# Two graph aggregations: a list of (tile, block) visits over 70 whole blocks in place of blocks padded for each node tile

## The chip, the cores and the metric

The kernel runs on one core of a Trainium2 chip. The metric is the device time in microseconds of one execution; the median of three runs is given. PE is TensorE, DVE VectorE, ACT ScalarE, POOL GpSimd, SP SyncE. The rows below come from one profiled execution of the kernel before.

## The reference, cut

A small graph network on 3125 nodes of 256 features. Its 53125 edges are sorted by destination. Four layers follow each other, each added to x; the first and the third are the aggregations that the change touches:

```python
def L0_gnn(x, src, dst, edge_attr):            # attention over incoming edges
    h = x @ Wn.T + bn
    a = leaky_relu(sum((h[src] + edge_attr @ We.T + be) * attn, -1), 0.01)
    a = exp(a - segment_max(a, dst)[dst])
    a = a / (segment_sum(a, dst)[dst] + 1e-16)
    return relu(segment_sum(h[src] * a[:, None], dst))

def L1_gnn(x, src, dst, edge_weight):          # a sparse matrix, rows src, columns dst
    h = segment_sum(edge_weight[:, None] * (x @ W)[dst], src) + bias
    return relu(batchnorm(h))

x = x + L0_gnn(layernorm(x), ...)
x = x + mixture_of_8_experts(layernorm(x))
x = x + L1_gnn(layernorm(x), ...)
x = x + gated_mixture_of_4_experts(layernorm(x))   # with its own graph of 32768 edges
```

## The kernel before

Nodes lie in NT = 25 tiles of 128, edges in NC = 416 chunks of 128. BG = 6 chunks are a block. The stages run one behind the other, with barriers between them: `emit_setup` loads inputs and makes constants; a layernorm and projection writes the node table to DRAM; `emit_sort_edges` sorts the last layer's graph; `emit_edge_scores` gives every edge its score, ranks the edges by source tile and fills `rec` with records; `emit_aggregate` "a0" is the first aggregation. The first experts ("f0") follow, beside which POOL scatters the edge records to DRAM, from where they come back ordered by source tile; then another projection, `emit_aggregate` "a1", the batch norm and the last layer.

`emit_aggregate` works tile by tile. For each chunk POOL gathers the 128 table rows that the chunk's index column names (an indirect DMA, L589), a [128 x 128] matrix of weights has in row e and column n the weight of edge e if its node is node n of the tile, else zero, and PE multiplies the two and adds into one PSUM bank for the tile (L619), between an opening (L612) and a closing matmul (L623) by zeros. Matmuls are float32 and stand as two instructions each in the trace. Six slots of indices, rows and weights, one per chunk of a block, are used again and again: ACT copies chunk i's index column into slot i when the matmul of slot i in the block before is done (`put_indices`, L574), POOL waits for that copy before it gathers, PE waits for the gather and the weights.

In a0 blocks are chosen for each tile, so a block at the border of two tiles is gathered for both. `S.ranges`, made at the end of `emit_setup` out of a POOL reduction (L189) and a chain of small DVE steps (L247 to L277), has for each tile its number of blocks and its first chunk. DVE scans each tile's blocks for the largest score of each node (`scan`, two tiles ahead), PE and DVE turn and spread the maxima (`find_max`, `negate_max`, `spread_max`, `keep_max`), DVE writes the negated maximum or a huge negative number for each edge and node (`mask_blocks`, L684 and L723), and ACT makes the weights as exponentials of [128 x 128] (L786). `finish_tile` divides by the sum of the weights (the 257th column), takes the positive part and adds to x, tile by tile beside other work. In a1 the records of each source tile are padded to whole blocks (`S.eranges`, at most 95 blocks), DVE makes each chunk's weights in one step (L658) when the chunk's slot is free, and adds the bias to the closed tile (L661).

The order of work around the change is that of the program on each engine's queue, with semaphore waits written by hand.

Of the kernel before, what the change touches and what calls it, by code (L numbers as in the profile page):

```python
# [11 lines left out]
ALU = mybir.AluOpType  # L12
ACT = mybir.ActivationFunctionType
AX = mybir.AxisListType
# [14 lines left out]
RING = 4  # L29
KB = -(-NC // BG) + 1  # L30
# [17 lines left out]
EBLOCKS = NC // BG + 1 + NT  # L48
ES = EBLOCKS * BG
PACK = 512  # L50
# [101 lines left out]
def emit_setup(nc, S, A):  # L152
# [3 lines left out]
    made, loaded, tables, wide, prods, dve1, cols, small = (sem("su_" + n) for n in (  # L156
        "made", "loaded", "tables", "wide", "prods", "dve1", "cols", "small"))
    laned = sem("su_laned")
    with ExitStack() as ctx:
# [9 lines left out]
        span = sb("span", [P, 2, NC], F32)  # L169
        spanmax = sb("spanmax", [P, 2, NC], F32)  # L170
        has = sb("has", [P, 2, NC], F32)
        key = sb("key", [P, 2, NC], F32)
        ends = sb("ends", [P, 2], F32)
        cnt = sb("cnt", [P, 2], F32)
        starts = sb("starts", [P, KB], F32)
        word = sb("word", [P, NT], F32)
# [5 lines left out]
        @block.gpsimd  # L182
        def _(pool):
            nc.gpsimd.iota(S.iota[:], [[1, NP]], base=0, channel_multiplier=0,
                           allow_small_or_imprecise_dtypes=True).then_inc(made, 1)
            nc.gpsimd.iota(S.lane[:], [[1, 1]], base=0, channel_multiplier=1,
                           allow_small_or_imprecise_dtypes=True).then_inc(made, 1)
            pool.wait_ge(tables, 2)
            nc.gpsimd.partition_all_reduce(spanmax[:].rearrange("p a c -> p (a c)"),  # L189
                                           span[:].rearrange("p a c -> p (a c)"), P, bass.bass_isa.ReduceOp.max).then_inc(wide, 1)  # L190

        @block.sync
        def _(sp):
            for dst, src in ((dsti[:], A["dst_pc"]), (S.src[:], A["src_pc"]), (spj[:], A["src_pj"]),
# [6 lines left out]
                             (S.ew[:], A["ew_pc"])):  # L201
# [4 lines left out]
            sp.wait_ge(loaded, 16 * 13)  # L206

        @block.vector
        def _(v):
# [3 lines left out]
            nc.vector.tensor_scalar(S.tri[:], S.iota[:, 0:P], S.lane[:, 0:1], None, ALU.is_gt)  # L213
            nc.vector.tensor_copy(S.iotab[:], S.iota[:, 0:P])
# [5 lines left out]
            v.wait_ge(loaded, 16 * 12)  # L220
            nc.vector.tensor_scalar(tilei[:], dsti[:], 7, None, ALU.logical_shift_right)
            nc.vector.tensor_copy(S.dstf[:], dsti[:])
            v.drain()
            nc.vector.tensor_copy(span[:, 0, :], tilei[:, 0:NC])
            v.drain()
            nc.vector.tensor_scalar(span[:, 1, :], span[:, 0, :], -1.0, None, ALU.mult)
            v.drain().then_inc(tables, 2)

# [17 lines left out]
            v.wait_ge(wide, 1)  # L246
            nc.vector.tensor_scalar(has[:, 0, :], spanmax[:, 0, :], S.lane[:, 0:1], None, ALU.is_ge)  # L247
            nc.vector.tensor_scalar(has[:, 1, :], spanmax[:, 1, :], -1.0, S.lane[:, 0:1], ALU.mult, ALU.is_le)
            nc.vector.tensor_scalar(key[:, 0, :], S.iota[:, 0:NC], 1.0, None, ALU.add)
            nc.vector.tensor_scalar(key[:, 1, :], S.iota[:, 0:NC], -1.0, float(NC), ALU.mult, ALU.add)  # L250
            v.drain()
            nc.vector.tensor_tensor(has[:, 0, :], has[:, 0, :], has[:, 1, :], ALU.mult)
            v.drain()
            nc.vector.tensor_tensor(key[:], key[:], has[:, 0, :].unsqueeze(1).to_broadcast([P, 2, NC]), ALU.mult)
            v.drain()
            nc.vector.tensor_reduce(ends[:], key[:], AX.X, ALU.max)
            v.drain()

            nc.vector.tensor_scalar(starts[:], S.iota[:, 0:KB], float(BG), None, ALU.mult)
            nc.vector.tensor_scalar(cnt[:, 1:2], ends[:, 1:2], -1.0, float(NC), ALU.mult, ALU.add)  # L260
            v.drain()
            nc.vector.tensor_scalar(cnt[:, 1:2], cnt[:, 1:2], float(NC - BG), None, ALU.min)
            v.drain()
            nc.vector.tensor_tensor(cnt[:, 0:1], ends[:, 0:1], cnt[:, 1:2], ALU.subtract)
            v.drain()
            nc.vector.tensor_scalar(starts[:], starts[:], cnt[:, 0:1], None, ALU.is_lt)
            v.drain()
            nc.vector.tensor_reduce(cnt[:, 0:1], starts[:], AX.X, ALU.add)
            v.drain()
            nc.vector.tensor_scalar(cnt[:, 0:1], cnt[:, 0:1], 2.0, None, ALU.max)  # L270
            v.drain().then_inc(cols, 1)
            v.wait_ge(small, 1)
            nc.vector.tensor_scalar(word[0:1, :], ps[0:1, 8 + 1:8 + 1 + NT], float(PACK), None, ALU.mult)
            v.drain()
            nc.vector.tensor_tensor(word[0:1, :], word[0:1, :], ps[0:1, 8 + 32:8 + 32 + NT], ALU.add)
            v.drain()
            nc.vector.tensor_copy(S.ranges[0:1, :], word[0:1, :])  # L277
# [3 lines left out]
        def _(pe):  # L281
# [7 lines left out]
            for k in range(KD):  # L289
                ins = nc.tensor.matmul(ps[:, 3:4], attn_wide[:, k, :], bsum[:, k:k + 1],  # L290
                                       start=(k == 0), stop=(k == KD - 1))
            ins.then_inc(prods, 1)
            pe.wait_ge(cols, 1)
# [1544 lines left out]
```

## Time and profile before

| | us |
|---|---|
| median of 3 runs | 3793.25 (3787.13 to 3795.55) |
| profiled execution | 3808.61 |
| its span, first to last instruction | 3806.8 |
| POOL busy, a0 gathers (462) | 475.2 |
| POOL idle before them | 293.9 |
| POOL busy, a1 gathers (444) | 422.0 |
| POOL idle before them | 316.8 |
| PE busy, a0 / a1 matmuls | 443.5 / 421.9 |

Over the whole span PE is busy 70%, POOL 50%, DVE 40%, ACT 20%. These are means over stages with different limits; what a change in one stage is worth has to be read from the stretch of that stage.

### The profile page before, as it was taken

How to read it: one execution, taken by the hardware profiler on the slowest of the kernel's cores; microseconds unless marked ns; L12 is line 12 of the kernel's file. 1: busy time of each engine (PE TensorE's matmuls, PEld its weight loads, DVE VectorE, ACT ScalarE, POOL GpSimd, SP SyncE). 2: the span in 40 equal slices, each digit the busy share in tenths (PEclk: the TensorE clock that was granted, in tenths of full speed). 3: DMA queues.
4: the chain of work that ended last, by engine and by line, in shares of the span. 5: the costliest groups of instructions: out<-in, count | busy, mean ns of one | idle time of the engine just before them, and what ended most of it. 6: DMA issues, size and time to landing. Idle time of an engine off the chain costs nothing. (4 is left out here: it accounts for less than half of the span.)

```text
span 3806.8 us, 45291 instructions
## 1 busy us (share of the span) xinstructions
PE 2663.7 (70%) x10550; PEld 1805.0 (47%) x10551; DVE 1516.9 (40%) x2973; ACT 761.4 (20%) x2605; POOL 1901.0 (50%) x1926
## 2 busy tenths in 40 slices
PE   3249688477777665889989996676767746988900
PEld 2225588233333334667667675333333335666600
DVE  5774555666666653122222223222222242101175
ACT  1126000133333332212222221111111112221200
POOL 0000666366666661666666662566666602666602
PEclk9555555566666665999999998657666666999955
DMA  2012333133333331100000001333333301110001
GB/s 74 27 35 70 135 144 140 50 85 88 86 85 89 84 82 21 33 12 12 12 12 12 14 1 33 86 89 92 90 88 90 92 13 35 19 20 8 8 37 37
DMA packets 124781, 213.24 MB, mean 56 GB/s; under 512 B 56097, under 2 KB 82806, under 8 KB 122422
## 3 DMA queue, kind: packets, MB, share of 16 engines
q0 software_dynamic: 75808, 125.28, 13.6%
q1 hardware_dynamic: 48918, 87.37, 6.8%
q8 instruction: 18, 0.29, 0.0%
q14 instruction: 37, 0.30, 0.0%
HBM read 196.99 MB, written 15.52 MB: 56 GB/s over the span
## 5 line engine op out<-in xcount | busy, mean ns | idle before, releaser
L589 POOL DMA_INDIRECT a0rows<-table,a0idx x462 | 475.2, 1029 | 293.9 <-ACT a0idx L574 174.3
L589 POOL DMA_INDIRECT a1rows<-table,a1idx x444 | 422.0, 950 | 316.8 <-ACT a1idx L574 187.3
L619 PE MATMUL a0ps<-a0rows,a0w 128*128 128x257 f32 x924 | 443.5, 612 | 177.2 <-DMA a0rows<-table,a0idx 90.4
L619 PE MATMUL a1ps<-a1rows,a1w 128*128 128x256 f32 x888 | 421.9, 597 | 188.7 <-DMA a1rows<-table,a1idx 138.1
L1050 POOL DMA_INDIRECT erecords<-k_rece x416 | 404.7, 973 | 219.7 <-issue 99.9
L878 PE MATMUL f0up<-k_xnT,f0w 128*128 x1280 | 382.4, 451 | 72.4 <-ACT f0hid L910 39.3
L1050 POOL DMA_INDIRECT records<-k_recg x288 | 300.9, 1045 | 227.1 <-POOLq L956 74.4
L1370 POOL DMA_INDIRECT gt_land<-table_gat,gt_source x281 | 266.1, 947 | 291.8 <-DVEq L1399 140.8
L619 PEld LDWEIGHTS a0ps<-a0rows,a0w 128*128 128x128 f32 x924 | 227.7, 285 | 387.0 <-issue 210.0
L619 PEld LDWEIGHTS a1ps<-a1rows,a1w 128*128 128x128 f32 x888 | 208.8, 276 | 402.1 <-issue 304.9
L888 PE MATMUL f0dn<-f0w,f0hid 128*128 128x256 f32 x1600 | 358.1, 381 | 7.9 <-issue 7.3
L878 PEld LDWEIGHTS f0up<-k_xnT,f0w 128*128 128x128 f32 x1280 | 242.7, 196 | 206.3 <-issue 61.0
L888 PEld LDWEIGHTS f0dn<-f0w,f0hid 128*128 128x128 f32 x1600 | 306.2, 191 | 52.8 <-issue 10.8
L829 DVE SCALAR_TENSOR_TENSOR k_x<-f0dn,k_gate,k_x 128x256 f32 (+1 forms) x200 | 89.3, 480 | 521.9 <-PE f0dn L888 377.9
L910 ACT ACTIVATE f0hid<-f0up,f0b1now 128x384 f32<-128x384 f32 (+1 forms) x320 | 167.3, 528 | 541.8 <-PE f0up L878 380.7
L658 DVE TENSOR_SCALAR a1w<-k_iota,k_elane,k_eweight 128x128 f32<-128x128 f32 x444 | 147.1, 367 | 268.3 <-PE a1ps L619 164.0
L1597 PE MATMUL f1up<-k_xnT,gt_arena 128*128 x640 | 193.1, 457 | 38.7 <-DVE gt_arena L1414 13.9
L574 ACT COPY a1idx<-k_esource 128x1 int32 x444 | 82.9, 191 | 580.6 <-PE a1ps L619 384.0
L1607 PE MATMUL f1dn<-gt_arena 128*128 128x256 f32 x800 | 187.6, 389 | 15.7 <-issue 15.3
L471 PEld LDWEIGHTS es_ps<-k_we_attn,es_ea 128*128 128x128 f32 x832 | 182.0, 332 | 6.1 <-issue 5.8
L346 POOL MEMSET k_erec<- 128x570 int32 x1 | 0.8, 849 | 366.1 <-POOLq L1073 366.1
L471 PE MATMUL es_ps<-k_we_attn,es_ea 128*128 128x1 f32 x832 | 177.9, 348 | 3.1 <-issue 2.9
(388 smaller groups left out, 3267.8 us busy)
## 6 DMA issues: line engine op xcount, KB each, us to landing
es_ea<-in_eaT SPq DMA_DIRECT2D x16, 1664.0 KB
es_lane<-lane_row SPq DMA_DIRECT2D x16, 832.0 KB
so_rowl<-glane_row SPq DMA_DIRECT2D x32, 256.0 KB
a0rows<-table,a0idx POOLq DMA_INDIRECT x462
a1rows<-table,a1idx POOLq DMA_INDIRECT x444
erecords<-k_rece POOLq DMA_INDIRECT x416
table<-k_tbl SPq DMA_DIRECT2D x10, 650.0 KB, 3.6
records<-k_recg POOLq DMA_INDIRECT x288
```

Of the source, the lines that this page charges most:

```text
L471: nc.tensor.matmul(ps[i][:, 2, c:c + 1], ea[:, i, c * P:(c + 1) * P], S.we_attn[:, 0:1], start=True, stop=True).then_inc(step, 1)
L589: pool.indirect_dma_start(rows[:, i, 0:TW], None, table, bass.IndirectOffsetOnAxis(ap=idx[:, i:i + 1], axis=0)).then_inc(gathered[i], 16)
L619: nc.tensor.matmul(sum_of(t), w[:, i, :], rows[:, i, 0:width], start=False, stop=False).then_inc(agg_done, 1)
L658: nc.vector.tensor_scalar(w[:, i, :], S.iota[:, 0:P], S.elane[:, bass.ds(c + i, 1)], S.eweight[:, bass.ds(c + i, 1)], ALU.is_equal, ALU.mu ...
L829: nc.vector.scalar_tensor_tensor(x_of(j), down[j][:, 0:D], gate_of(j), x_of(j), ALU.mult, ALU.add).then_inc(added, 1)
L878: ins = nc.tensor.matmul(up[q % 2][:, 0:size], w1[:, k, m * P:(m + 1) * P], S.xnT[:, k, bass.ds(g * (U * P) + a * P, size)], start=(k == 0 ...
L888: ins = nc.tensor.matmul(down[j][:, 0:D], hid[half][:, k, (j - a) * P:(j - a + 1) * P], w2[:, k, :], start=(k == 0), stop=(k == KH - 1))
L910: nc.scalar.activation(hid[half][:, m, :], up[q % 2][:, 0:(b - a) * P], ACT.Gelu, bias=bias_now[:, m:m + 1]).then_inc(hid_ready, 1)
L1050: pool.indirect_dma_start(self.rec_dram, bass.IndirectOffsetOnAxis(ap=self.rec[:, c + 1, 0:1], axis=0), self.rec[:, c + 1, 1:R], None).the ...
L1370: pool.indirect_dma_start(land[:, j, :], None, S.table_gat, bass.IndirectOffsetOnAxis(ap=source[:, j:j + 1], axis=0)).then_inc(gathered[la ...
L1597: ins = nc.tensor.matmul(up[q % 2][:, 0:size], w1[:, k, m * P:(m + 1) * P], S.xnT[:, k, bass.ds(g * (U * P) + a * P, size)], start=(k == 0 ...
L1607: ins = nc.tensor.matmul(down[j][:, 0:D], hid[half][:, k, (j - a) * P:(j - a + 1) * P], w2[:, k, :], start=(k == 0), stop=(k == KH - 1))
```

## The change

Both aggregations go over the same 70 whole blocks (420 chunks) in order, without padding for tiles. A visit is a pair of tile and block; there are 70 + 24 = 94, since each of the 24 borders between tiles lies in some block, which is then visited once for each tile. The list of visits (`visit0`, `visit1`: tile and block of each) and the count of matmuls after which a block is done (`release0`, `release1`) are made by `visit_tables`, `count_visits` and `keep_visits`, at the end of setup for a0 and of the edge scores for a1. Indices, rows, weights and the PSUM sum each have two halves. ACT copies six index columns at once, POOL waits once per block, and SP turns each landed gather into one count (`landed`) that PE waits for. For each visit DVE makes six weights in one step each, comparing the edge's node with the tile's 128 nodes; after PE's six matmuls DVE adds the PSUM sum to an accumulator of all tiles in SBUF. In a0 the softmax's weights of all edges are made first: a running maximum over edges of equal destination, forward and backward, by scans over 104 rows of 512 edges, with a carry from row to row; the largest of both, turned back to the chunks' layout, is subtracted from the scores, and one exponential gives `share`. The division by the sum, the positive part and the addition to x come once, at the end, over all tiles. `S.away`, which breaks the scans between destinations, is made by POOL during the sort.

```diff
+NB = -(-NC // BG)
+VISITS = NB + NT - 1
+RQ = 4
+RR, RW = NC // RQ, RQ * P
-ES = EBLOCKS * BG
+ES = NB * BG
 def emit_setup
-            pool.wait_ge(tables, 2)
-            nc.gpsimd.partition_all_reduce(spanmax[:].rearrange("p a c -> p (a c)"),
+                             (first_dst[:], A["dst_pc"][0:1, BG:NB * BG + 1:BG].rearrange("a g -> g a"))):
+            visit_tables(nc, v, S, last, S)
+            keep_visits(nc, v, S, ps, 8, S.visit0, S.release0)
+            count_visits(nc, pe, S, ps, 8, S).then_inc(prods, 1)
 def emit_edge_scores
+                nc.vector.tensor_tensor(base[:, bass.ds(t + 1, 1)], base[:, bass.ds(t, 1)], incl[:, NC - 1:NC], ALU.add)
-                nc.vector.tensor_scalar(under[:], starts[:], incl[:, NC - 1:NC], None, ALU.is_lt)
-                nc.vector.tensor_reduce(cnt[:], under[:], AX.X, ALU.add)
+            visit_tables(nc, v, S, last, S)
+            keep_visits(nc, v, S, psr, 0, S.visit1, S.release1)
+def visit_tables(nc, v, S, last, to):
+    nc.vector.tensor_tensor(last[:], last[:], S.lane[0:NB, 0:1], ALU.add)
+    v.drain()
+    nc.vector.tensor_scalar(to.passed[:], S.iota[0:NB, 0:P], last[:, 0:1], None, ALU.is_gt)
+    nc.vector.tensor_scalar(to.free[:], last[:], float(BG), float(BG + 2 * BG), ALU.mult, ALU.add)
+def keep_visits(nc, v, S, ps, at, visit, release):
+    nc.vector.tensor_tensor(visit[0:1, 0, :], S.iota[0:1, 0:VISITS], ps[0:1, at:at + VISITS], ALU.subtract)
+    nc.vector.tensor_copy(visit[0:1, 1, :], ps[0:1, at:at + VISITS])
+    nc.vector.tensor_copy(release[0:1, :], ps[0:1, at + P:at + P + NB])
 def emit_aggregate
+        def tile_at(eng, v):
+            return eng.value_load(visit[0:1, 0, bass.ds(v, 1)], min_val=0, max_val=NT - 1)
         @block.gpsimd
+            with pool.Fori(0, NB // 2) as o:
+                for u in range(2):
                     pool.reg_add(count, count, 1)
                     pool.wait_ge(indexed, 1)
                     pool.wait_ge(indexed, count)
+                    for i in range(BG):
+                        at = (u * BG + i) * TW
+                        pool.indirect_dma_start(rows[:, at:at + TW], None, table,
+                                                bass.IndirectOffsetOnAxis(ap=idx[:, u, i:i + 1], axis=0)).then_inc(gathered[u][i], 16)
+        @block.sync
+                    for i in range(BG):
+                        sp.wait_ge(gathered[u][i], o * 16 + 16)
+                        sp.sem_inc(landed, 1)
         @block.tensor
+            with pe.Fori(0, VISITS // 2) as o:
+                for u in range(2):
+                    v = pe.snap(2 * o + u)
+                    g = pe.value_load(visit[0:1, 1, bass.ds(v, 1)], min_val=0, max_val=NB - 1)
+                    pe.wait_ge(evac, v + 1)
+                        pe.wait_ge(weighed, v * BG + i + 1)
+                        pe.wait_ge(landed, g * BG + i + 1)
+                        nc.tensor.matmul(ps[u][:, 0:width], w[:, u, i, :], rows[:, bass.ds(at + i * TW, width)],
+                                         start=(i == 0), stop=(i == BG - 1)).then_inc(agg_done, 1)
         @block.vector
+            def share_out(n, u):
+                t = tile_at(v, n)
+                for i in range(BG):
+                    nc.vector.tensor_scalar(w[:, u, i, :], S.iota[:, bass.ds(t * P, P)], node[:, bass.ds(c + i, 1)],
+                                            share[:, bass.ds(c + i, 1)], ALU.is_equal, ALU.mult).then_inc(weighed, 1)
                 v.drain()
+            def add_up(n, u):
+                t = tile_at(v, n)
+                part = acc[:, bass.ds(t * width, width)]
+                v.wait_ge(agg_done, n * BG + 3 * BG)
+                nc.vector.tensor_tensor(part, part, ps[u][:, 0:width], ALU.add).then_inc(evac, 1)
+            if softmax:
+                for d in range(2):
+                    nc.vector.tensor_tensor_scan(mass[:, d, :], S.away[:, d, :], S.away[:, d, :], 0.0, ALU.min, ALU.min)
+                v.wait_ge(rowed, 2)
+                nc.vector.tensor_tensor_scan(best[:, 1, :], S.away[:, 1, :], psB[0:RR, :], -BIG, ALU.add, ALU.max)
+                nc.vector.tensor_tensor_scan(best[:, 0, :], S.away[:, 0, :], psF[0:RR, :], -BIG, ALU.add, ALU.max)
+                v.wait_ge(expd, 1)
+            share_out(v.snap(0), 0)
+            share_out(v.snap(1), 1)
+            v.wait_ge(cleared, 1)
+            with v.Fori(1, VISITS // 2) as o:
+                for u in range(2):
+                    n = v.snap(2 * o + u)
+                    add_up(v.snap(n - 2), u)
+                    share_out(n, u)
+            nc.vector.tensor_tensor(acc3[:, 0:HELD, 0:D], acc3[:, 0:HELD, 0:D],
+                                    rden[:, 0:HELD].unsqueeze(2).to_broadcast([P, HELD, D]), ALU.mult)
+            nc.vector.scalar_tensor_tensor(x3[:, 0:HELD, :], acc3[:, 0:HELD, 0:D], 0.0, x3[:, 0:HELD, :], ALU.max, ALU.add)
+            nc.vector.tensor_tensor(x3[:, HELD:NT, :], x3[:, HELD:NT, :], acc3[:, HELD:NT, 0:D], ALU.add)
         @block.scalar
+                nc.scalar.activation(share[:, 0:NC], top[:], ACT.Exp).then_inc(expd, 1)
+            with act.Fori(1, NB // 2) as o:
+                for u in range(2):
+                    ready = act.value_load(release[0:1, bass.ds(g - 2, 1)], min_val=3 * BG, max_val=(VISITS + 2) * BG)
+                    act.wait_ge(agg_done, ready)
+                    nc.scalar.copy(idx[:, u, :], source[:, bass.ds(g * BG, BG)]).then_inc(indexed, 1)
+                for t in range(HELD, NT):
+                    ins = nc.scalar.activation(acc3[:, t, 0:D], acc3[:, t, 0:D], ACT.Relu, scale=rden[:, t:t + 1])
 def emit_sort_edges
+            sp.dma_start(near_i[:], A["dst_near"]).then_inc(near_in, 16)
+        @program.gpsimd
+            nc.gpsimd.tensor_copy(near[:], near_i[:])
+                nc.gpsimd.tensor_tensor(S.away[:, d, :], near[:, 2 * d, :], near[:, 2 * d + 1, :], ALU.subtract)
+            nc.gpsimd.tensor_tensor(S.away[:], S.away[:], S.away[:], ALU.mult)
+            nc.gpsimd.tensor_scalar(S.away[:], S.away[:], -BIG, None, ALU.mult)
```

## Rows read from the trace of the kernel before

**Rows 1.** Page, costliest groups: count | busy us, mean ns | idle before, releaser.
```profile
L589 POOL DMA_INDIRECT a0rows<-table,a0idx x462 | 475.2, 1029 | 293.9 <-ACT a0idx L574 174.3
L589 POOL DMA_INDIRECT a1rows<-table,a1idx x444 | 422.0, 950 | 316.8 <-ACT a1idx L574 187.3
```
**Rows 2.** Stretches inside a0 and a1, columns in the first row.
```profile
core 0: us, PE busy (x) PEld busy (x) DVE busy (x) ACT busy (x) POOL busy (x), PEclk, DMA share, GB/s
...
900.00:1100.00 200.00, 144.61 (x310) 75.33 (x311) 135.81 (x181) 62.70 (x252) 133.38 (x130) 0.64 0.32 87
...
2700.00:2900.00 200.00, 143.69 (x306) 71.06 (x306) 50.10 (x150) 25.88 (x139) 126.52 (x134) 0.66 0.33 89
```
**Rows 3.** One line's instructions: duration ns min/median/max, first and last start.
```profile
L1377 POOL DMA_INDIRECT gt_arena<-gstate,k_gend x25: 943/947/947, 3708.3 to 3738.3; - x25
```
**Rows 4.** The same view, gathers of both stages and a1's weights.
```profile
L589 POOL DMA_INDIRECT a0rows<-table,a0idx x462: 943/949/1732, 706.1 to 1446.5; - x154
L589 POOL DMA_INDIRECT a1rows<-table,a1idx x444: 943/949/1025, 2401.3 to 3053.9; - x148
...
L658 DVE TENSOR_SCALAR a1w<-k_iota,k_elane,k_eweight x444: 328/346/579, 2400.7 to 3050.0; 128x128 f32<-128x128 f32 x148
```
**Rows 5.** Waits of POOL, 2400 to 3065 us: total us, times, longest.
```profile
POOL a1rows L589 <- ACT a1idx L574: 187.3, 61, 85.2
```
**Rows 6.** Timeline inside a1: start us, us, engine, line [idle before, releaser].
```profile
2702.94 0.19 ACT L574 COPY a1idx<-k_esource 128x1 int32 x1 [0.66 <-PE a1ps L619]
2703.79 0.19 ACT L574 COPY a1idx<-k_esource 128x1 int32 x1 [0.66 <-PE a1ps L619]
...
2704.46 0.19 ACT L574 COPY a1idx<-k_esource 128x1 int32 x1 [0.48 <-PE a1ps L619]
...
2704.85 0.95 POOL L589 DMA_INDIRECT a1rows<-table,a1idx  x1 [0.30 <-ACT a1idx L574]
2704.89 0.19 ACT L574 COPY a1idx<-k_esource 128x1 int32 x1 [0.24 <-PE a1ps L619]
...
2942.30 0.95 POOL L589 DMA_INDIRECT a1rows<-table,a1idx  x1 [2.54 <-ACT a1idx L574]
...
2945.19 0.69 PE L619 MATMUL a1ps<-a1rows,a1w 128*128 128x256 f32 x2 [0.93 <-DMA a1rows<-table,a1idx]
```
**Rows 7.** Timeline of PE where a1 closes and opens a tile.
```profile
2747.38 0.69 PE L623 MATMUL a1ps<-k_iota,k_zeros 1*128 1x256 f32 x2
2748.45 1.21 PE L612 MATMUL a1ps<-k_iota,k_zeros 1*128 1x256 f32 x2 [0.38 <-issue]
```
**Rows 8.** Timeline of DVE between two tiles of a1.
```profile
2431.45 0.42 DVE L661 TENSOR_TENSOR k_agg<-a1ps,k_bias_row 128x256 f32 x1 [9.37 <-PE a1ps L623]
2432.88 1.57 DVE L658 TENSOR_SCALAR a1w<-k_iota,k_elane,k_eweight 128x128 f32<-128x128 f32 x5 [1.00 <-issue]
```
**Rows 9.** Timeline at the first and the last instructions of a0.
```profile
704.84 0.70 DVE L691 MEMSET a0top<- 128x768 f32 x1 [2.04 <-issue]
...
737.75 4.64 PE L619 MATMUL a0ps<-a0rows,a0w 128*128 128x257 f32 x12 [1.13 <-ACT a0w L786]
...
1446.53 0.94 POOL L589 DMA_INDIRECT a0rows<-table,a0idx  x1 [0.30 <-issue]
...
1455.71 0.43 DVE L737 TENSOR_TENSOR k_x<-k_x,a0relu 128x256 f32<-128x256 f32 x1
```
**Rows 10.** Groups of instructions elsewhere on DVE: a scan and a wide step.
```profile
L394 DVE TENSOR_TENSOR_SCAN es_incl<-es_pst,es_zero 128x416 f32<-128x416 f32 x25 | 25.4, 1015 | 27.7 <-issue 17.6 <-PE es_pst L461 10.1
...
L1029 DVE SCALAR_TENSOR_TENSOR k_x<-k_agg,k_x 128x6400 f32<-128x6400 f32 x1 | 6.8, 6826 | 0.1
```
**Rows 11.** Timeline at the end of setup: first, middle and last of the chain.
```profile
42.18 0.43 DVE L247 TENSOR_SCALAR su_has<-su_spanmax,k_lane 128x416 f32<-128x416 f32 x1
...
46.47 0.20 DVE L259 TENSOR_SCALAR su_starts<-k_iota 128x71 f32<-128x71 f32 x1
...
49.04 0.17 DVE L277 CAST k_ranges<-su_word 1x25 int32<-1x25 f32 x1
```
**Rows 12.** Groups: the edge scores' ranking matmul and what PE waited for before it.
```profile
L460 PE MATMUL es_psr<-es_tilehot,es_trib 128*128 (+1 forms) x25 | 12.9, 514 | 23.1 <-DVEq L384 19.2 <-DVEq L401 3.3 <-issue 0.6
```

More of the change, by code:

```diff
@@ L155, in emit_setup @@
     sem = S.sem
-    made, loaded, tables, wide, prods, dve1, cols, small = (sem("su_" + n) for n in (
-        "made", "loaded", "tables", "wide", "prods", "dve1", "cols", "small"))
+    made, loaded, prods, dve1 = (sem("su_" + n) for n in ("made", "loaded", "prods", "dve1"))
     laned = sem("su_laned")
@@ L168, in emit_setup @@
         tilei = sb("tilei", [P, NCP], I32)
[L169 to L176, printed above, removed]
+        first_dst, last = sb("firstdst", [NB, 1], I32), sb("last", [NB, 1], F32)
         spj = sb("spj", [P, NC], I32)
@@ L317, in emit_edge_scores @@
         trib, onesb = sb("trib", [P, P], BF16), sb("onesb", [P, P], BF16)
-        blocks, base, cnt = (sb(n, [P, 1], F32) for n in ("blocks", "base", "cnt"))
-        starts, under = sb("starts", [P, KB], F32), sb("under", [P, KB], F32)
-        row = sb("row", [P, NT + 1], F32)
+        base = sb("base", [P, NT + 1], F32)
+        below, last = sb("below", [NB, NT - 1], F32), sb("last", [NB, 1], F32)
         ps = [ctx.enter_context(nc.psum_tensor(f"es_ps{i}", [P, 3, 512], F32)) for i in range(2)]
@@ L378, in _ @@
             nc.vector.memset(pos[:], 0.0)
[L379 to L381 removed]
+            nc.vector.memset(base[:], 0.0)
             nc.vector.tensor_tensor(tile_hot[:], S.srct[:, 0:NC].unsqueeze(1).to_broadcast([P, NT, NC]),
@@ L483, in _ @@
                 rank_tile(t)
-def tile_range(nc, eng, S, t):
-    word = eng.value_load(S.ranges[0:1, bass.ds(t, 1)], min_val=2 * PACK, max_val=NT * KB * PACK)
-    return eng.snap(word // PACK), eng.snap(word % PACK)
-def chunk_of(nc, eng, g, g0, c0):
-    return eng.snap(nc.s_assert_within(c0 + (g - g0) * BG, 0, NC, skip_runtime_bounds_check_because=
-                                       "a tile's blocks end within a block of its last chunk"))
-def slot_of(nc, eng, g, blocks, size):
-    return eng.snap(nc.s_assert_within(g * size, 0, (blocks - 1) * size, skip_runtime_bounds_check_because=
-                                       "whole blocks of all tiles are at most so many"))
+            pe.wait_ge(listed, 1)
@@ new lines, in _ @@
+                v.wait_ge(expd, 1)
[7 more added lines that the diff above has]
+                    share_out(n, u)
+            for u in range(2):
+                add_up(v.snap(VISITS - 2 + u), u)
+                v.drain()
+            if not softmax:
+                return
```

440 lines of the change are left out of this document (156 added, 284 removed).

## The prediction, made before the changed kernel was run

> **What bounds the kernel now.** I read the page's list of costly groups first [rows 1]. The two costliest are the row gathers of the two aggregations, both on POOL: 462 of 1.03 us and 444 of 0.95 us. POOL is busy 475 and 422 us there and idle 294 and 317 us before them. So neither stage is bound by an engine that is always busy. The stretches inside them say so for every engine [rows 2]: in 200 us PE is busy 145 and 144, POOL 133 and 127, DVE 136 and 50, ACT 63 and 26, the DMA engines a third, and TensorE's granted clock averages 0.64 to 0.66, so it changes between 1.2 and 2.4 GHz inside the stage.
>
> Next, the floor. Twenty-five gathers that stand unrolled later in the kernel, the first sixteen with no wait between them, start over 30.0 us, 1.25 us apart, though each lasts 0.95 [rows 3]. The 0.30 between them is the queue's own. Everything above 1.25 per gather is waiting: in the second aggregation first and last gather lie 652.6 us apart, 1.47 each, in the first 740.4, 1.60 each [rows 4]. What ends the longer gaps is the index copy of ACT: in the second stage 61 times, 187.3 us, less the one of 85.2 ahead of the stage: 1.7 us for each of 60 [rows 5]. That copy waits until a matmul has freed its slot, and at a tile's end PE, DVE and ACT hand over in a row before it does. This chain around POOL bounds both stages.
>
> **The change, part by part.** *Fewer gathers, and none waits for its own slot.* Blocks are no longer padded for each tile, so each aggregation gathers 70 x 6 = 420 chunks. There are two halves of rows and indices; a half is copied and gathered as soon as all visits of the block two earlier are done. If that is early enough POOL runs at its floor: 420 x 1.25 = 525 us, 7.5 us a block.
>
> *More matmuls.* 94 visits x 6 = 564 per aggregation. At 1.2 GHz index copies that follow matmuls lie 0.85 us apart, at 2.4 GHz 0.43 [rows 6], so PE needs 479 or 243 us, both under 525. Each visit also begins with a register load. At a tile's opening, which has one too, two pairs of matmuls start 1.07 apart at 2.4 GHz [rows 7], 0.64 over the pitch. At 1.2 GHz I take 0.2, as the sequencer can run ahead of a slower array: 479 + 94 x 0.2 = 498. The bound, 479 + 60 = 539, would just pass the floor.
>
> *When a block comes free.* A gather that starts at 2942.30 feeds its matmul at 2945.19, 2.9 us later [rows 6]. The relay through SP, which this trace does not show, costs between nothing and the 0.39 from an index copy's start to POOL's [rows 6]; I take 0.2. Gathers land in order, so behind its wait stand only later relays. With a block starting at 0, the sixth chunk starts multiplying at 6.25 + 3.1 = 9.35. A one-visit block ends at 10.6; copy and hop are 0.5, so 11.1, with 3.9 us to spare before 15.0. In the 24 blocks that two tiles share a second visit follows: 1.05 + 5 x 0.85 + 1.2 to the last matmul's end, then 0.5, gives 16.3 at 1.2 GHz, 1.3 us late; at 2.4 GHz it is 13.6, in time. The bounds are 0 and 24 x 1.3 = 31 us per stage. I take 20, nearer the slow end, because a first visit paced by gathers leaves PE partly idle, as in the rows where the mean clock is 0.64 to 0.66 [rows 2]. Behind ACT's wait for a free block stand only later index copies, behind POOL's for indices the six gathers that need them.
>
> *DVE.* Per visit: an add from PSUM of 0.42, 1.0 us until the next weights start (2431.45 + 0.42 to 2432.88), six weights, a drain, and another register load of up to 1.0, which usually falls into the wait for PE. Five weights took 1.57 in a row [rows 8], so six are 1.9: 0.42 + 1.0 + 1.9 + 0.1 + 1.0 = 4.4 us, 94 times 414 us, hidden beside POOL. If each weight took the longest 0.58 [rows 4], a visit would be 6.0 and a stage 566: a rival below. Behind the add's wait for PE stand the weights of the same half, which PE needs one visit later.
>
> *The first stage's start.* Now the first matmul comes 32.9 us after the stage's first instruction [rows 9]. The new softmax must be whole before any weight. In a row: four scans of 512 columns, by 1.015 us for 416 [rows 10] 1.25 each, 5.0; the carry between the row groups, two short scans, five small copies and three PE hops, 3.0; two fix-ups of 512, by 6.83 us for 6400 [rows 10] 0.55 each, 1.1; eight PE transposes, half of them on the path, 2.0; two copies, a flip matmul, a maximum and a difference over 416 columns, 4.1; the exponential 0.5; some fifteen drains and semaphores of 0.1, 1.5; register load and first weight, 1.4; instruction fetch, 1.4. The small steps among these are estimates from such steps at setup's end, where ten and a PE hop lie between 46.47 and 49.21 [rows 11]. Sum 20 us; bounds 15 and 33, the upper being the start of now. Meanwhile POOL issues its first 12 gathers (15 us) and stops until block 0 is done.
>
> *The first stage summed.* 20, then 5.5 for block 0's visit and 0.5 to POOL; 68 blocks x 7.5 = 510; stalls 20; less 1.25 to the last gather's start; 7 to the last matmul's end (1446.53 to 1455.71 is 9.2 now, with the closing matmul and four DVE steps [rows 9]); the add 0.5. The division, once per tile and beside other work until now, stands at the end: two short steps 0.6, then three wide steps of 3072, 3072 and 3328 columns, by 6.83 for 6400 [rows 10] 10.1; ACT's 13 tiles run beside them. Sum 573. Now it is 1455.71 + 0.43 - 704.84 = 751.3 [rows 9]. **Gain 178.**
>
> *The second stage summed.* First to last gather 419 x 1.25 = 524, stalls 20: 544 for 652.6 [rows 4]; the end loses the closing matmul, 0.9 by its pitch. ACT's fill of the accumulators (6400 columns, some 6 us) follows the first index copies and is over before the first add needs it, some 12 us in. **Gain 109.**
>
> *The rest.* Setup loses the chain from 42.18 to 49.21 [rows 11], 7.0, for three small copies, 0.5, and swaps a few conversions: gain 6 (0 if the added strided load, last on SP's queue, held DVE). In the edge scores the ranking is about 1 us shorter per tile, but the ranking's matmuls wait for DVE, after the start, for 3.3 us in all [rows 12], so nothing is gained; making the list at the end, about 2, uses up what the last two tiles save. In the sort SP's queue gets one more load behind three and POOL four elementwise steps, while the stage ends on PE much later: I take a loss of 2, bounds 0 and 10. The record table of 420 columns instead of 570: gain 1.5.
>
> Sum: 178 + 109 + 6 + 1.5 - 2 = 292. The profiled execution took 3808.6 (span 3806.8), 0.4% above the median of 3793.25; the sum gives 3516 against it and **3500** against the median.
>
> A rule speaks against building weights on DVE beside gathers. First the row: with 444 weights beside 444 gathers, a gather's longest is 1.025 us against a median of 0.949 [rows 4]. The Trainium skill, page "SBUF — State Buffer", section "SBUF: two separate sides", says that a vector operation in a two-port mode keeps GpSimd from writing its descriptors until it ends. By the row the time is 3500, by the rule the second rival's; the trace agrees with the rule at most in the 0.08 us of that longest gather.
>
> **The rivals.** (1) *DVE's visits become the bound.* At 6.0 us a visit a stage lasts 566 instead of 545: 42 more in both, 3543. If the two halves did not overlap at all, a visit would be PE's 5.3 plus 0.42 + 1.0 + 0.3, 7.0, a stage 660: 3730. For it: a weight beside a gather takes up to 0.579 [rows 4], and two steps now hang on a register. Against: five in a row took 1.57 [rows 8]. Chance 0.13, most of it below 3640.
> (2) *Slower: weights hold back POOL.* If each of 2 x 564 weights delayed POOL by its own 0.3 us, 338 us come back: 3838. It decides from 292 / 1128 = 0.26 us per weight. Against it stands the longest gather [rows 4]; for it, that the first stage's gathers average 0.08 more, beside wide DVE work [rows 1]. Chance 0.04.
> (3) *The two halves don't do what they are for: POOL still waits at each block.* If that costs 1.7 as now [rows 5], 70 x 1.7 = 119 instead of 20 in each stage: 3698. Against: 3.9 us to spare in 46 of 70 blocks. Chance 0.07.
> (4) *No stall and a short start.* If PE holds 2.4 GHz both stalls vanish, 3460; with a start of 15, 3455. It lies inside the forecast's range.
>
> **How the numbers follow.** Forecast (POOL at its floor, stalls of 0 to 31, start of 15 to 33, the rest within 10): 3450 to 3540, chance 0.70; beyond its fast end 0.06. Rivals 0.13, 0.07, 0.04. From 3440 to 3610 lie the forecast, most of the first rival and part of the fast end, about 0.82. Faster by over 0.2% (about what a measurement of this kernel can tell from no change) holds all but rival 2 and a sliver: 0.95; same 0.01; slower 0.04.
>
> **What would show it.** Right: 420 gathers 1.25 us apart in each stage; idle of POOL on ACT's copy only after shared blocks, about 1 us; first matmul some 20 us after the first stage's start; granted clock as now or higher. Wrong: gathers over 1.0 us, or DVE as what ends PE's idle time (rivals 1, 2); a gap after every block (rival 3); a matmul 4 us or more behind its gather in mid-stage, by which DMA would be the bound.

## The result: slower, and the profile after

The changed kernel takes 3880.2 us (median of 8 runs, 3874.4 to 3888.4) against 3792.4 for the kernel before (8 runs on the same chip): ratio 1.0234, 95% interval 1.0223 to 1.0245. Forecast were 3500 us and a range of 3440 to 3610; the time moved the other way. The profiled execution's span is 3878.7 us against 3806.8.

The first question is where the 71.9 us between the spans lie. The view of POOL's groups, after (answers to [rows 1]):

```profile
L510 POOL DMA_INDIRECT a0rows<-table,a0idx x420 | 401.3, 955 | 361.8 <-ACT a0idx L673 217.6 <-issue 118.2 <-ACT a0idx L659 26.1
L510 POOL DMA_INDIRECT a1rows<-table,a1idx x420 | 399.5, 951 | 413.2 <-ACT a1idx L673 208.7 <-issue 204.5
```

and the view of that line by tile, with shortest, median and longest in ns and the first and last start (answers to [rows 4]):

```profile
L510 POOL DMA_INDIRECT a0rows<-table,a0idx x420: 940/946/2431, 703.9 to 1440.0; - x140
L510 POOL DMA_INDIRECT a1rows<-table,a1idx x420: 940/946/1077, 2399.0 to 3126.6; - x140
```

The gathers are the 420 that were expected, and they are not slow: mean 0.95; only the first of the first stage takes 2.43, beside the scans of the new softmax. But first and last lie 736.1 and 727.6 us apart instead of 525. Before it was 740.4 and 652.6, so the first aggregation gained 4 us and the second lost 75; all else adds up to 1 us. POOL waits 217.6 and 208.7 us for the index copies of L673, and the view of waits says how:

```profile
POOL a0rows L510 <- ACT a0idx L673: 217.6, 31, 10.8
POOL a1rows L510 <- ACT a1idx L673: 208.7, 24, 10.9
```

31 and 24 waits of 7 and 9 us, where the forecast had 24 of at most 1.3. The busy times by stretch, in the order of [rows 2], only say that PE, POOL and ACT do less per time than before, at the same mean clock (DVE does less in the first stage, where its work changed, and a little more in the second):

```profile
900.00:1100.00 200.00, 123.82 (x296) 68.71 (x294) 52.54 (x174) 3.53 (x18) 110.25 (x117) 0.65 0.29 78
2700.00:2900.00 200.00, 128.49 (x308) 73.81 (x308) 54.16 (x182) 3.72 (x19) 104.17 (x110) 0.63 0.26 73
```

One of the waits in the timeline of the first aggregation (start, duration, engine, line; in brackets the idle time before):

```profile
1038.80 0.95 POOL L510 DMA_INDIRECT a0rows<-table,a0idx  x1 [0.30 <-issue]
...
1044.79 1.20 PE L564 MATMUL a0ps<-a0rows,a0w 128*128 x2 [3.00 <-issue]
...
1046.30 0.94 POOL L510 DMA_INDIRECT a0rows<-table,a0idx  x1 [0.30 <-issue]
1050.57 0.42 DVE L585 TENSOR_TENSOR a0acc<-a0acc,a0ps 128x257 f32 x1 [12.63 <-remote]
...
1051.13 7.19 PE L564 MATMUL a0ps<-a0rows,a0w 128*128 x23 [5.14 <-DVE a0acc L585]
...
1056.08 0.20 ACT L673 COPY a0idx<-k_src 128x6 int32 x1 [20.69 <-PE a0ps L564]
...
1057.05 0.94 POOL L510 DMA_INDIRECT a0rows<-table,a0idx  x1 [9.80 <-ACT a0idx L673]
```

The gather of 1038.80 feeds its matmul at 1044.79, 6.0 us later; the five before it took 3.0. That visit's last matmul ends at 1046.0, yet DVE adds it at 1050.57, and PE's next visit, whose rows and weights were there, begins at 1051.13. (The view puts that down to the add; but PE needs only the add before it, done at 1035.65.) Its end frees the half, ACT copies, and POOL, idle since 1047.24, goes on at 1057.05. Nothing that the engines' rows show was late. The register and wait instructions are, which the page does not count as busy; asked for by line, for a stretch before the stall and for the stall, they say (SPq, PEldq, DVEq are the engines' sequencers):

```profile
L562 PEldq ALU_OP  x15: 32/32/32, 1018.4 to 1033.0; - x15
L563 PEldq ALU_OP  x15: 32/32/32, 1018.5 to 1033.1; - x15
L497 DVEq TENSOR_LOAD <-k_visit x6: 299/306/317, 1018.0 to 1031.2; - x6
...
L562 PEldq ALU_OP  x3: 32/700/701, 1038.0 to 1044.0; - x3
L563 PEldq ALU_OP  x3: 32/698/699, 1038.1 to 1045.4; - x3
L497 DVEq TENSOR_LOAD <-k_visit x1: 699/699/699, 1041.9 to 1041.9; - x1
L497 DVEq SEQ_ASSERT  x1: 700/700/700, 1044.7 to 1044.7; - x1
L519 SPq EVENT_SEMAPHORE  x9: 5/17/700, 1037.8 to 1049.6; - x9
```

An addition in a register takes PE 0.03 us until 1038 and 0.70 after it; loads and checks on DVE and waits on SP take 0.70 as well, so three engines are slow at once, with one or two instructions to each tick of 0.70. The fetching of code doesn't show as the reason: the DMA queue that the trace calls that of instructions moved one packet between the first stage's first and last gather and two in the second. Counting in the trace's own records the register, load, branch and check instructions of 0.6 to 0.8 us in the two stages, there are 602, in 48 episodes of some 500 us in all, and 212 waits of SP over 0.5 us besides. Semaphores lag as well: the last increment that the add of 1050.57 waits for is recorded at 1050.42, 4.4 us after the matmul's end. Call a run a row of gathers with less than 0.65 us between the end of one and the start of the next. An episode begins at the 10th to 12th gather of a run (once the 14th), and mostly ends 3 to 4 us after the run's last gather starts. I call it the crawl. A run has 17 gathers on average after the change; before it had 11 and 9 in the two stages. POOL itself never slows; it stops because the crawl keeps the half from coming free, and its stop ends the crawl.

The kernel before had it too, in a view that the prediction never opened. ACT's register line, kernel before:

```profile
L573 ACTq ALU_OP  x755: 5/35/701, 705.0 to 3049.5; - x189
```

A longest of 0.70 beside a median of 0.035. By the same count 135 such instructions lay in the first aggregation, on ACT and DVE, and 40 in the second, on DVE.

### The profile page after: what moved, and what is told of

Its sections match the earlier page's. It is cut to its first block and busy times, and to the rows that moved or that the text cites. A ratio compares the mean times of both kernels' runs of the same rounds, so it can differ in the third digit from the quotient of the medians.

```text
span 3878.7 us, 44896 instructions
## 1 busy us (share of the span) xinstructions
PE 2621.6 (68%) x10759; PEld 1837.5 (47%) x10760; DVE 1278.8 (33%) x3077; ACT 491.0 (13%) x1393; POOL 1816.6 (47%) x1864
## 5 line engine op out<-in xcount | busy, mean ns | idle before, releaser
L564 PE MATMUL a1ps<-a1rows,a1w 128*128 x1128 | 472.4, 559 | 277.9 <-issue 158.7
L564 PE MATMUL a0ps<-a0rows,a0w 128*128 x1128 | 464.0, 551 | 271.4 <-issue 150.6
L510 POOL DMA_INDIRECT a1rows<-table,a1idx x420 | 399.5, 951 | 413.2 <-ACT a1idx L673 208.7
L510 POOL DMA_INDIRECT a0rows<-table,a0idx x420 | 401.3, 955 | 361.8 <-ACT a0idx L673 217.6
L564 PEld LDWEIGHTS a1ps<-a1rows,a1w 128*128 128x128 f32 x1128 | 267.8, 266 | 482.5 <-issue 452.8
L564 PEld LDWEIGHTS a0ps<-a0rows,a0w 128*128 128x128 f32 x1128 | 265.5, 263 | 470.8 <-issue 439.1
L585 DVE TENSOR_TENSOR k_agg<-k_agg,a1ps 128x256 f32 x94 | 39.6, 421 | 472.9 <-DMA erecords<-k_rece 225.4
L585 DVE TENSOR_TENSOR a0acc<-a0acc,a0ps 128x257 f32 x94 | 39.8, 423 | 450.9 <-remote 198.7
L577 DVE TENSOR_SCALAR a0w<-k_iota,k_dstf,a0share 128x128 f32 x564 | 158.9, 357 | 85.2 <-issue 85.2
L577 DVE TENSOR_SCALAR a1w<-k_iota,k_elane,k_eweight 128x128 f32 x564 | 156.1, 353 | 81.7 <-issue 73.0
```

The costliest lines, as they stand in the source:

```text
L510: pool.indirect_dma_start(rows[:, at:at + TW], None, table, bass.IndirectOffsetOnAxis(ap=idx[:, u, i:i + 1], axis=0)).then_inc(gathered[u] ...
L564: nc.tensor.matmul(ps[u][:, 0:width], w[:, u, i, :], rows[:, bass.ds(at + i * TW, width)], start=(i == 0), stop=(i == BG - 1)).then_inc(ag ...
L577: nc.vector.tensor_scalar(w[:, u, i, :], S.iota[:, bass.ds(t * P, P)], node[:, bass.ds(c + i, 1)], share[:, bass.ds(c + i, 1)], ALU.is_equ ...
```

## The experiments

Theory A: the crawl is the cause, and it comes from too many sequencer instructions beside an unbroken run of gathers. Theory B: the order of visits and two halves hold the copies back by themselves. Theory C: an unbroken run of gathers crawls whatever else is done. Counts per gather in the table are sequencer instructions (register, load, branch, check, wait) between a stage's first and last gather; long ones are those of 0.6 to 0.8 us other than waits, in both stages. Not all rows come from the same chip, so each has the kernel before on its own chip beside it. The runs with five halves (e2, e5, e6, e7, e9, e10) let POOL run ahead: their last matmul comes 17 to 28 us behind the last gather, that of the others 5 to 13, so the column of gathers shows those stages too short by the difference.

| run | a gather | long | first to last gather, us | time, us | before | ratio |
|---|---|---|---|---|---|---|
| before | 11.2 / 9.4 | 175 | 740.4 / 652.6 | 3792.4 | | 1 |
| after | 11.9 | 602 | 736.1 / 727.6 | 3880.2 | 3792.4 | 1.0234 |
| e1 wide weights | 10.0 | 274 | 667.4 / 653.5 | 3735.9 | 3791.0 | 0.9855 |
| e2 five halves | 11.1 | 1071 | 695.0 / 699.7 | 3832.7 | 3791.0 | 1.0097 |
| e3 no change | 11.9 | 581 | 737.3 / 731.6 | 3890.4 | 3791.0 | 1.0260 |
| e4 drain each gather | 12.1 | 0 | 1522.6 / 1512.8 | 5439.8 | 3791.0 | 1.4341 |
| e5 blocks | 7.5 | 130 | 630.3 / 629.7 | 3726.5 | 3857.3 | 0.9670 |
| e6 blocks, SP loaded | 14.9 | 140 | 705.3 / 708.3 | 3893.9 | 3857.3 | 1.0092 |
| e7 e1 and e2 | 9.3 | 530 | 644.6 / 639.4 | 3750.2 | 3857.3 | 0.9730 |
| e8 drain each block | 12.1 | 5 | 708.2 / 705.8 | 3853.4 | 3857.3 | 0.9995 |
| e9 blocks, six weights | 8.2 | 346 | 623.3 / 622.9 | 3685.1 | 3790.3 | 0.9741 |
| e10 e9, held register | 7.5 | 163 | 622.6 / 620.7 | 3690.8 | 3790.3 | 0.9743 |
| e11 drain each two blocks | 12.0 | 424 | 672.6 / 661.3 | 3740.8 | 3790.3 | 0.9875 |

**e1: fewer instructions.**

```diff
-for i in range(BG):
-    nc.vector.tensor_scalar(w[:, u, i, :], S.iota[:, bass.ds(t * P, P)], node[:, bass.ds(c + i, 1)],
-                            share[:, bass.ds(c + i, 1)], ALU.is_equal, ALU.mult).then_inc(weighed, 1)
+wide = lambda a: a[:, bass.ds(c, BG)].unsqueeze(2).to_broadcast([P, BG, P])
+nc.vector.tensor_tensor(w[:, u, :, :], S.iota[:, bass.ds(t * P, P)].unsqueeze(1).to_broadcast([P, BG, P]),
+                        wide(node), ALU.is_equal)
+v.drain()
+nc.vector.tensor_tensor(w[:, u, :, :], w[:, u, :, :], wide(share), ALU.mult).then_inc(weighed, 1)
...
+pe.wait_ge(weighed, v + 1)
 for i in range(BG):
-    pe.wait_ge(weighed, v * BG + i + 1)
```

> A visit's six weights are made by two wide operations and counted once, and the tensor engine waits for them once a visit. All else is as after the change. Theory A (the sequencers crawl): in the trace of after, register, load, branch and wait instructions of PE, DVE and SP last 0.70 us each in 48 episodes, each beginning 10 to 12 gathers after POOL started an unbroken run at 1.25 us, and POOL's waits of 7 to 9 us follow from it; what fills up is the number of such instructions beside the gathers (54.6 a visit, 11.9 a gather). This edit takes out about 5 on PE and 4 on DVE a visit, some 10 a gather left, against 9.4 in the second aggregation before, which hardly crawled. A expects the episodes to shrink and 3560 to 3740 us. Theory B (the second visit of a shared block, by the order of the visits and two halves of rows, holds the index copy back): nothing changes, 3865 to 3895 us.

3735.9 us, ratio 0.9855 (0.9825 to 0.9886), in A's range. The episodes also begin later in a run, the median between the 14th and 15th gather against the 11th after the change. The wide operations cost POOL something of its own, by its groups in e1:

```profile
L510 POOL DMA_INDIRECT a1rows<-table,a1idx x420 | 425.3, 1013 | 314.8 <-issue 206.7 <-ACT a1idx L675 108.1
L510 POOL DMA_INDIRECT a0rows<-table,a0idx x420 | 418.9, 997 | 275.5 <-ACT a0idx L675 130.9 <-issue 118.6 <-ACT a0idx L661 26.0
```

POOL's waits for copies halve (217.6 and 208.7 to 130.9 and 108.1), while a gather's mean grows from 0.95 to 1.00 and 1.01.

**e2: five halves of rows and indices** (`rows` of 5 x 6 chunks, `g % 5` for `g % 2`, loops of 14 x 5).

> Rows and indices have five halves instead of two, so POOL can run five blocks ahead of the last visit; all else as after the change. Theory B (release of a half by the second visit): POOL's 55 waits (217.6 + 208.7 us) all but vanish, each stage falls by 150 to 200 us, 3480 to 3580 us. Theory A (the sequencers crawl while POOL runs gathers without a gap): POOL only runs on for longer, the crawl lasts longer and the blocks are consumed no sooner, 3820 to 3940 us, with more sequencer instructions of 0.70 us than after the change.

1.0097 (1.0066 to 1.0129): 48 us less than the change, by far not B's 300 or more, and within A's 3820 to 3940. Long instructions rise from 602 to 1071, but not because POOL runs on for longer, as was expected: its runs stay at 16 and 18 gathers on average. The crawl begins earlier in them, at the 6th gather against the 11th (medians); why is open. POOL's waits in e2:

```profile
L510 POOL DMA_INDIRECT a0rows<-table,a0idx x420 | 399.8, 952 | 322.8 <-ACT a0idx L673 174.8 <-issue 121.3 <-ACT a0idx L659 26.7
L510 POOL DMA_INDIRECT a1rows<-table,a1idx x420 | 398.4, 949 | 386.5 <-ACT a1idx L673 184.0 <-issue 118.2 <-ACT a1idx L659 84.2
```

With room for five blocks it still waits 175 and 184 us. B falls.

**e3: register additions on SP** (two `sp.reg_add(spare, spare, 1)` after each relayed gather).

> SP adds 1 to a spare register twice after each relayed gather: 840 gathers, 1680 register instructions of about 0.035 us on an engine that idles, nobody waits for them. Theory A (too many sequencer instructions beside the gathers): 13.9 instead of 11.9 instructions a gather, the crawl begins after 8 or 9 gathers instead of 10 to 12, and the time rises to 3910 to 3990 us. Theory B: no difference, 3865 to 3895 us.

The compiled program does not hold the additions: SP has the same 11.9 a gather with the rest. So e3 is a repeat of the changed kernel (1.0260, interval 1.0229 to 1.0290) and tells nothing of A. e6 asks again.

**e4 and e8: gaps between gathers.** e4 puts a small fill and a drain after each gather, e8 one drain ahead of each block:

```diff
 pool.wait_ge(indexed, count)
+pool.drain()
```

> POOL writes eight columns of zeros into a tile of its own and drains after each gather, which stretches the pitch of its gathers from 1.25 to some 1.5 to 1.6 us; all else as after the change. Theory A (the crawl needs gathers without a gap): at 1.5 to 1.6 us the second aggregation before had no crawl; POOL's floor is 420 x 1.55 = 651 us a stage against 736 and 728 now, so with the crawl gone it is faster although POOL does more: 3680 to 3840 us. Theory B: 840 x 0.3 = 252 us are added to POOL's path, of which its waits of 426 us hide a part: 3880 to 4060 us.

> After the change with one drain on POOL ahead of each block, which lets its six gathers land first (about 2.3 us without a gather after each 7.5 us; e4 had such a gap after every gather, 3.6 us a gather, and no instruction of 0.70 us). Theory A and C (the crawl needs an unbroken run of 10 to 12 gathers): no crawl, a stage takes 70 x 9.8 = 686 us instead of 736 and 728: 3770 to 3830 us. Theory B (order of the visits): 70 x 2.3 us a stage are added, 3950 us or more.

e4 had no long instruction, as A says, but the drain waits for the gather to land, 2.3 us and not 0.3: a pitch of 3.6 and 1.4341 times the time before. Its time tells nothing of B. (The second aggregation before, which the expectation takes as free of the crawl, has the 40 long instructions named above.) e8 settles that the gaps count: with the 12 instructions a gather of the changed kernel, long ones fall from 602 to 5. The line of PE that read 0.70 first in the stall above (L562 there), in e8, with a single long one:

```profile
L563 PEldq ALU_OP  x940: 32/32/699, 723.9 to 3098.2; - x188
```

The stages take 708.2 and 705.8 us, though 70 x 2.6 = 182 us of drains were added to each: ratio 0.9995 (0.9976 to 1.0015) against 1.0234. In microseconds it is 3853, above the 3770 to 3830 expected, on a chip where the kernel before takes 3857.

**e5 and e7: a block passed on once.** e7 is e1 and e2 together. e5 is e7 with one landing semaphore a half, and PE waits for rows once a visit:

```diff
-    for i in range(BG):
-        sp.wait_ge(gathered[u][i], o * 16 + 16)
-        sp.sem_inc(landed, 1)
+    sp.wait_ge(gathered[u], o * (16 * BG) + 16 * BG)
+    sp.sem_inc(landed, 1)
...
+pe.wait_ge(landed, g + 1)
 for i in range(BG):
-    pe.wait_ge(landed, g * BG + i + 1)
```

> e1's wide weights and e2's five halves together, and one landing semaphore a half: SP passes a block on once, when its six gathers have landed, and PE waits once a visit for rows and once for weights. Some 30 sequencer instructions a visit are left (PE 9, DVE 14, ACT 4, POOL 2, SP 1), 6.8 a gather against 11.9 after the change, 10.6 in e1 and 9.4 in the second aggregation before. Theory A (crawl from too many of them beside the gathers): no instruction of 0.70 us is left in the two stages, POOL keeps 1.25 us from the first to the last gather, 420 x 1.25 = 525 us a stage instead of 736 and 728, less some 7 us a stage for the block's later start: 3460 to 3560 us. Theory C (the crawl comes from unbroken gathers alone, whatever the others do): POOL runs unbroken for longer than ever, crawl as in e2 and 3700 us or more.

> e1's wide weights with e2's five halves, rows still passed on chunk by chunk: 10.6 instructions a gather. Theory A: still more than can be kept up, POOL runs on for longer before the crawl stops it, as in e2: 3650 to 3735 us, crawl episodes there, more than e1's 281 us in all. If the gain of e5 comes from the deeper ring and not from the fewer instructions, this one is as fast as e5.

e5 is 0.9670 (0.9640 to 0.9700) of the time before, 3.3% less where the change takes 2.3% more; but 630 us a stage are not the 525 + 7 expected. Long instructions are down to 130, not to none. C falls for the long instructions: POOL's runs are as long as in e2 (16 and 18 gathers on average; seven of 30 or more against two there) with an eighth of them. For the late increments it does not fall, as e10 shows below. POOL's groups in e5:

```profile
L510 POOL DMA_INDIRECT a1rows<-table,a1idx x420 | 432.1, 1029 | 283.3 <-issue 123.1 <-ACT a1idx L660 84.6 <-ACT a1idx L674 75.7
L510 POOL DMA_INDIRECT a0rows<-table,a0idx x420 | 430.7, 1026 | 227.3 <-issue 121.5 <-ACT a0idx L674 79.8 <-ACT a0idx L660 26.0
```

Some 78 us a stage are still waits for copies and 31 are longer gathers. e7, on the same chip, is 24 us slower than e5 at 530 long instructions; its 3750 is above the 3735 expected, on a chip where the kernel before takes 3857. By the ratios the deeper ring gives 1.3% beside fewer instructions (e1 to e7) and 1.4% without them (the change to e2), and passing on by block a further 0.6% (e7 to e5).

**e6: e5 with idle instructions on SP** (48 times `sp.sem_inc(spare, 1)` after each block, for which nobody waits).

> e5 with 48 more instructions on SP after each block: each adds 1 to a semaphore for which nobody waits. SP idles there for some 5 us of 7.5, so they delay nothing by themselves. 6.8 + 8 = 14.8 sequencer instructions a gather. Theory A (one limit for the instructions of all engines): the crawl is back on PE and DVE, 3700 to 3950 us. Theory A' (each engine's own sequencer is what is too slow, PE's and DVE's): no crawl, the time of e5 within 20 us.

3893.9 against e5's 3726.5 on the same chip: 167 us from 6720 increments of 0.017 us. The line of SP in e6:

```profile
L521 SPq EVENT_SEMAPHORE  x6720: 1/17/1440, 715.3 to 3128.3; - x198
```

745 of SP's waits and increments took over 0.5 us in the two stages, none in e5, and PE waits some 200 us a stage for SP's relay. It is not the increments by themselves: from 3 us after a stage's last gather on, none of the 395 that are left takes over 0.02 us. A's time came; where the crawl shows did not: it is on SP itself, and the long instructions of PE, DVE and SP's registers stay at 140. They only begin earlier in a run, at the 8th gather against the 15th in e5 (medians). So an engine's own instructions count most, what they delay is whatever hangs on that engine, and the sum over all engines (14.9 a gather here) is no measure of the loss.

**e9 and e10: six weights again, and a register kept.** e9 is e5 with the change's six operations a visit, counted once; e10 keeps the visit's tile number in a register instead of loading it twice.

```diff
 def share_out(n, u):
     t = tile_at(v, n)
+    v.reg_mov(held[u], t)
...
 def add_up(n, u):
-    t = tile_at(v, n)
+    t = v.snap(nc.s_assert_within(v.snap(held[u]), 0, NT - 1, ...))
```

> e5 with the weights made as the change makes them, by six operations with one tensor input each, counted once a visit. In e5 the wide operations with two tensor inputs went with gathers of up to 1.75 us (mean 1.03 against 0.95 after the change), some 30 us a stage. Theory A: the gathers are back at 0.95 (60 us less in the two stages), and five more instructions a visit, some 9.4 a gather, give 0 to 60 us of it back as crawl: 0.950 to 0.970 of the time before on the same chip (e5 0.967). If the long gathers of e5 were the crawl and not the wide operations, their mean stays over 1.0.

> e9, and the visit's tile number is kept in a register of DVE from its weights to its sum instead of being loaded a second time: one load, its address and its check less a visit, some three instructions, 0.6 to 0.7 a gather. Theory A: less crawl than e9, 10 to 50 us faster, 0.940 to 0.962 of the time before. If only the gathers' unbroken run counts, the same as e9 within 8 us.

```profile
L510 POOL DMA_INDIRECT a0rows<-table,a0idx x420 | 400.5, 954 | 250.5 <-issue 129.6 <-ACT a0idx L672 94.2 <-ACT a0idx L658 26.7
L510 POOL DMA_INDIRECT a1rows<-table,a1idx x420 | 398.9, 950 | 307.8 <-issue 132.3 <-ACT a1idx L672 92.5 <-ACT a1idx L658 82.9
```

The gathers of e9 are back at 0.95, so e5's long ones came with the two-input operations. The time gains nothing by it (0.9741 against e5's 0.9670, on another chip), as 346 long instructions stand where e5 had 130; both ratios (0.9741 and 0.9743, intervals within 0.9705 to 0.9777) miss the expected ranges. e10 halves the long instructions to 163 and is no faster, so here their number no longer sets the time. The largest wait of PE is another, in e10:

```profile
PE a0ps L563 <- DVEq L581: 279.2, 52, 16.0
```

That is the drain that counts the weights. DVE's own wait before it, 258.1 us, is again put down to no engine. The timeline of e10 shows one such wait:

```profile
1135.84 2.86 PE L563 MATMUL a0ps<-a0rows,a0w 128*128 x12 [0.81 <-DVEq L581]
...
1139.31 1.63 DVE L579 TENSOR_SCALAR a0w<-k_iota,k_dstf,a0share 128x128 f32 x6 [0.84 <-issue]
...
1141.36 4.55 PE L563 MATMUL a0ps<-a0rows,a0w 128*128 x12 [2.65 <-DVEq L581]
...
1150.87 0.42 DVE L587 TENSOR_TENSOR a0acc<-a0acc,a0ps 128x257 f32 x1 [9.94 <-remote]
```

The add of 1150.87 belongs to the twelve matmuls of 1135.84, which end at 1138.7. DVE is done with the weights at 1140.9 and PE idle from 1145.9, yet PE's increments are recorded singly at 1142.19 and 1147.12 and then nine within 0.4 us from 1150.62 on. So the semaphores are late, not the order of DVE's work. In e10 29 and 31 of a stage's 94 adds start over 1 us after both their last matmul and DVE's step before the wait, 237 and 256 us in all; after the change 18 and 20, 58 and 63 us; in e8 none. Fewer instructions took most of the long instructions away, but not the late increments; gaps between gathers took both. How much of the 98 us a stage between e9 and e10 and the 525 is theirs stays open.

**e11: the drain of e8 ahead of every second block alone.**

> The changed kernel with POOL's drain of e8 ahead of every second block alone: 12 gathers, then a gap of about 2.6 us. Nothing else is altered, so 11.9 instructions a gather stay. Theory A: the crawl began after 10 to 12 unbroken gathers, so it has at most the last two of a run: 35 x (15 + 2.6) = 616 us a stage and some 10 to 40 us of crawl, against 736 and 728: 0.960 to 0.985 of the time before, that is 130 to 220 us less than the changed kernel by one line that makes POOL wait. Theory B: slower than the changed kernel.

3740.8 us, 0.9875 (0.9853 to 0.9898), a little above the range expected. One line that makes POOL wait turns 2.3% slower into 1.2% faster. 424 long instructions are left, from the last gathers of each run of 12, and the stages are 45 to 57 us above the 616 that the gaps alone would give.

## Why the prediction was wrong, point by point

- *What bounds the kernel, and the floor.* Right: within a run the gathers start 1.25 us apart, and POOL waits for the copies. What was not read is why: part of it was the crawl, in the register instructions of ACT and DVE, which [rows 1 to 12] leave out.
- *Fewer gathers.* Right: 420.
- **"The bounds are 0 and 24 x 1.3 = 31 us per stage."** This step, the stall at shared blocks, failed. It took the relay to be the only new delay behind a gather and let PE, DVE and SP issue at any time. Measured: 31 and 24 waits, 217.6 and 208.7 us. The reason is not the second visit (e2) but the crawl. What feeds it is the unbroken run of gathers, and the instructions that the change puts beside it: two loads a visit on DVE and one on PE, a wait for weights and one for rows per chunk on PE, a relay per gather on SP; 11.9 a gather at 1.25 us, where the second aggregation had 9.4 at 1.47. The change filled POOL's gaps, and the gaps were what kept the crawl small: e8 takes it away by gaps alone, e1 and e5 shrink it by fewer instructions, e6 brings a loss back by more of them, on SP. Why sequencers and increments slow down beside the gathers, and how much each kind of instruction weighs, stays open.
- *The copy's hop and the gather's latency.* 3.0 us to the matmul outside a stall (2.9 + 0.2 forecast); from copy to POOL 0.97, not 0.4 to 0.5, which adds some 0.5 to each of the 55 waits.
- *The first stage's start.* 20 forecast; the first copy is at 702.83 and the first matmul of rows at 720.0: 17.
- *The division at the end.* 10.1 forecast for three wide steps:

```profile
1453.03 3.36 DVE L648 TENSOR_TENSOR a0acc<-a0acc,a0rden 128x3072 f32<-128x3072 f32 x1
1456.47 3.36 DVE L651 SCALAR_TENSOR_TENSOR k_x<-a0acc,k_x 128x3072 f32<-128x3072 f32 x1
1459.74 3.62 DVE L653 TENSOR_TENSOR k_x<-k_x,a0acc 128x3328 f32<-128x3328 f32 x1
```

  10.3 measured.
- *The rest.* Up to the first gather 2.2 us are gained; setup, sort and list were summed to 4. Of the sort, whose loss was put at 2, the 32 wide comparisons alone took 40.8 us for 36.4.
- *Rival 1 (DVE's visits) and rival 2 (weights hold back POOL).* Neither. A weight takes 0.35, and a gather 0.951 on average beside 564 weights. The rule of the Trainium skill, page "SBUF — State Buffer", section "SBUF: two separate sides", says that a vector operation in a two-port mode, or with two tensor inputs against a GpSimd operation that reads SBUF, takes the port pair that both share. The change's one-input weights don't show it; the wide ones of e1 and e5, with two tensor inputs, agree with it: gathers of up to 1.73 us in e1's second stage and 1.75 in e5's (means 1.01 and 1.03).
- *Rival 3 (POOL still waits at each block).* Nearest to what came: 119 us a stage were allowed for it and 0.07 given, but by the handovers of before, at every block; it came at fewer places, for 7 to 9 us each.
- *The slower side* had 0.04 and stood on the wrong mechanism. A rival for "the sequencers don't keep up when POOL no longer waits" was missing, though a row of the trace of before would have named it.

## What to carry to other kernels

Count the sequencer instructions that a change puts beside an unbroken run of row gathers: loads from a list, waits per chunk and relays are not free there. With two halves 10 a gather were faster than before where 12 were slower, but that is no threshold: e10 still has late increments at 7.5, and e8 is free of the crawl at 12. Before forecasting, ask the trace for the longest register and wait instructions; here a longest of 0.70 us beside a median of 0.03 gave the warning. A wait that looks like loss on POOL may be what lets the other engines issue: taking it away can cost more than it gives.

## What the runs showed of the hardware that was not expected

- After 10 to 12 gathers at 1.25 us without a gap, register, load, check and wait instructions of PE, DVE and SP took 0.70 us instead of 0.02 to 0.3, and PE's semaphore increments arrived late, by 4.4 us in the stall shown and by 12 in e10's. Gathers kept their 1.25 us.
- A gap of some 2.6 us after six gathers removed it (602 long instructions to 5, e8).
- Which path the instructions, the increments and the gathers share stays open. The Trainium skill, page "NOTIFIC — the notification-queue block", section "7.1 Overflow: three behaviours, one of which stalls the engine", says that the block which delivers the records of what the engines do holds its producers up inside rather than lose a record; no run here shows whether that is the path. Each run here comes with a span from its first to its last instruction, so none shows whether an execution without such records would crawl.
- A drain on POOL waited for its gathers to land: a pitch of 3.6 instead of 1.25 us (e4).
